# Finishing the last two tile pairs of a fused attention and FFN kernel in smaller parts, and GpSimd's power ahead of its negation

## What was changed

Pair 6 is handed over in two halves (tiles 0-1 and 2-3), and pair 7 as a half (tiles 0-1) and two single tiles. The second half of pair 6 is formed in bank `bank_o[1]`, and tiles 2 and 3 of pair 7 in `bank_q` and `bank_k`. Each part has its own semaphore count, its own add and power on GpSimd and its own store. ScalarE squares the first half of pair 6 one step earlier, ahead of the last `silu_chunk`. In phase A, GpSimd negates the means behind the power, on a semaphore of its own; VectorE waits for it before it overwrites the moments.

```diff
         def halves(m):
 
 
+            if isinstance(m, int) and m == NM - 2:
+                return [range(0, J), range(J, FK)]
             if isinstance(m, int) and m == NM - 1:
-                return [range(0, J), range(J, FK)]
+                return [range(0, J)] + [range(k, k + 1) for k in range(J, FK)]
             return [range(0, FK)]
 
+        def parts_before(m):
+
+            return m + 1 if isinstance(m, int) and m == NM - 1 else m
+
         def y_tile(m, u, k):
-            y_bank = bank_o[1] if k in halves(m)[-1] and len(halves(m)) > 1 else bank_y[u]
+            y_bank = bank_y[u]
+            if isinstance(m, int) and m == NM - 2 and k >= J:
+                y_bank = bank_o[1]
+            if isinstance(m, int) and m == NM - 1 and k >= J:
+                y_bank = (bank_q, bank_k)[k - J]
             return y_bank[:, k * D:(k + 1) * D]
...
-                for n, tiles_of_half in enumerate(halves(m)):
-                    sequences = len(tiles_of_half) // J
-                    sp.wait_ge(y_done, m + n + 1 + FREE)
-                    sp.dma_start(out_view[:, bass.ds(m * GB + n, sequences), :],
-                                 y_out[:, u, tiles_of_half[0]:tiles_of_half[-1] + 1].rearrange("p (b j) d -> p b (j d)", j=J)
-                                 ).then_inc(out_stored[u], 16)
+                for n, part in enumerate(halves(m)):
+                    sp.wait_ge(y_done, parts_before(m) + n + 1 + FREE)
+                    sequences = len(part) // J
+                    if sequences:
+                        sp.dma_start(out_view[:, bass.ds(m * GB + part[0] // J, sequences), :],
+                                     y_out[:, u, part[0]:part[-1] + 1].rearrange("p (b j) d -> p b (j d)", j=J)
+                                     ).then_inc(out_stored[u], 16)
+                    else:
+                        b, j = divmod(part[0], J)
+                        sp.dma_start(out_view[:, m * GB + b, j * D:(j + 1) * D],
+                                     y_out[:, u, part[0]]).then_inc(out_stored[u], 16)
 
...
                 nc.gpsimd.tensor_tensor(var_all[:, u, LN1], mv1[:, u, :, 1], eps_col[:, 0:J], ALU.add).then_inc(means_ready, 1)
-                nc.gpsimd.tensor_tensor(neg_mean[:, tiles(b)], mv1[:, u, :, 0], minus_one[:], ALU.mult).then_inc(means_ready, 1)
+
+            def negate_mean1(b, u):
+
+                if not runs(b, NB):
+                    return
+                nc.gpsimd.tensor_tensor(neg_mean[:, tiles(b)], mv1[:, u, :, 0], minus_one[:], ALU.mult).then_inc(neg_mean_ready, 1)
 
...
                 if runs(i + 5, NB):
-                    pool.wait_ge(means_ready, (i + 6) * 2)
+                    pool.wait_ge(means_ready, i + 6)
...
                 nc.gpsimd.tensor_tensor(rstd, var, minus_half[:, 0:var.shape[1]], ALU.pow).then_inc(rstd_ready, 1)
+                negate_mean1(i + 5, v)
...
-                    pool.wait_ge(ms_y_ready, m + n + 1)
+                    pool.wait_ge(ms_y_ready, parts_before(m) + n + 1)
                     nc.gpsimd.tensor_tensor(ve_y[:, u, at], ms_y[:, u, at], eps_col[:, at], ALU.add).then_inc(ve_y_done, 1)
-                    pool.wait_ge(ve_y_done, m + n + 1)
+                    pool.wait_ge(ve_y_done, parts_before(m) + n + 1)
                     nc.gpsimd.tensor_tensor(rs_y[:, u, at], ve_y[:, u, at], minus_half[:, at], ALU.pow).then_inc(rs_y_ready, 1)
...
-            def y_mean_squares(m, u):
+            def y_mean_squares(m, u, parts=None):
                 if not runs(m, NM):
                     return
                 for n, half in enumerate(halves(m)):
-                    act.wait_ge(y_ps, m + n + 1)
+                    if parts is not None and n not in parts:
+                        continue
+                    act.wait_ge(y_ps, parts_before(m) + n + 1)
                     for k in half:
                         last = nc.scalar.activation(square_y[:, u, k], y_tile(m, u, k), ACT.Square,
                                                     scale=MS_SCALE, accum_out=ms_y[:, u, k:k + 1])
                     last.then_inc(ms_y_ready, 1)
 
             def step_b(m, u):
-                y_mean_squares(m - 2, u)
+                early = isinstance(m, int) and m == NM - 1
+                y_mean_squares(m - 2, u, (1,) if isinstance(m, int) and m == NM else None)
                 silu_chunk(m, 0, (u * HC + 0) % 2)
                 silu_chunk(m, 1, (u * HC + 1) % 2)
                 xn2T_hi_out(m + 1, 1 - u)
+                if early:
+                    y_mean_squares(m - 1, 1 - u, (0,))
                 silu_chunk(m, 2, (u * HC + 2) % 2)
 
...
+                if isinstance(b, int) and b >= 2:
+                    dve.wait_ge(neg_mean_ready, b - 1)
                 for j in range(J):
                     last = nc.vector.bn_aggr(mv1[:, u, j], st1[:, u, j])
...
             def step_a(i, u):
                 if runs(i + 5, NB):
+                    dve.wait_ge(neg_mean_ready, i + 4)
                     dve.wait_ge(st1_done, i + 6)
...
-                    dve.wait_ge(rs_y_ready, m + n + 1)
+                    dve.wait_ge(rs_y_ready, parts_before(m) + n + 1)
...
                     for c in range(HC):
                         last = nc.tensor.matmul(y_tile(m, u, k), hid[:, u, c, k * P:(k + 1) * P], wdT[:, c],
                                                 start=(c == 0), stop=(c == HC - 1))
-                if any(tiles_of_step[-1] == half[-1] for half in halves(m)):
-                    last.then_inc(y_ps, 1)
+                    if any(k == half[-1] for half in halves(m)):
+                        last.then_inc(y_ps, 1)
```

More of the change, by code:

```diff
@@ L176, in sandwich_block @@
         rstd2_waited = sem("rstd2_waited")
+        neg_mean_ready = sem("neg_mean_ready")
         ln2_ready = sem("ln2_ready")
@@ L288, in _ @@
             store(NM - 1, 1)
-            sp.wait_ge(out_stored[0], 16 + 16 * NM // 2)
-            sp.wait_ge(out_stored[1], 16 + 16 * NM // 2 + 16)
+            sp.wait_ge(out_stored[0], 16 + 16 * (NM // 2 - 1 + len(halves(NM - 2))))
+            sp.wait_ge(out_stored[1], 16 + 16 * (NM // 2 - 1 + len(halves(NM - 1))))
         @block.gpsimd
```

## What the kernel has to compute

```python
x = L0_attn_x                                    # (16, 256, 128) float32
x = x + _layernorm(attn(_layernorm(x), Wq, bq, Wk, bk, Wv, bv))
x = x + _layernorm(ffn(_layernorm(x), w_gate, w_up, w_down))

attn: Q, K, V = x Wq^T + bq, x Wk^T + bk, x Wv^T + bv
      softmax(Q K^T / sqrt(128)) V
ffn:  (silu(x wg^T) * (x wu^T)) wd^T             # hidden size 384
```

## The kernel as it stood

| what | value |
|---|---|
| time, median of 3 runs | 119.67 us (119.29 to 119.79) |
| span of the profiled execution | 118.0 us |
| TensorE busy over the span | 109.1 us (92%) |
| TensorE busy from 12 to 64 us, and from 76 to 108 us | 51.54 of 52.00 us, 32.00 of 32.00 us |
| TensorE busy from 0 to 12 us, and from 108 to 118 us | 9.70 of 12.00 us, 4.04 of 10.00 us |
| VectorE, ScalarE, GpSimd busy over the span | 85.2, 83.9, 52.8 us |
| mean granted TensorE clock | 0.996 of full speed |
| end of the last y matmuls (start 109.19 us, 2.84 us long) | 112.03 us |

### One profiled run, no edit

How to read it: one execution, slowest core, us unless ns; L and a number is a source line. 1 busy time by engine, 2 the same in 40 slices (tenths; PEclk the granted TensorE clock), 3 DMA queues, 4 the chain that set the end, 5 groups by cost and what they waited for, 6 DMA issues and landing times.

```text
span 118.0 us, 2853 instructions
## 1 busy us (share of the span) xinstructions
PE 109.1 (92%) x744; PEld 98.0 (83%) x744; DVE 85.2 (72%) x294; ACT 83.9 (71%) x314; POOL 52.8 (45%) x123
## 2 busy tenths in 40 slices
PE   4799999999999999999999999999999999999900
PEld 4778899999999998988978779898989898989900
DVE  0499988887888898695797689677969696928070
ACT  4234697999999999997989998937373747472620
POOL 4364796366566663453535058943030303030450
PEclk9999999999999999999999999999999999999998
DMA  4699300000000000000000000002020202020232
GB/s 89 170 260 350 109 8 0 0 3 3 0 0 0 0 0 0 6 0 0 3 0 3 6 0 0 0 0 94 0 89 0 89 0 89 3 89 8 89 120 64
DMA packets 6157, 5.14 MB, mean 44 GB/s; under 512 B 768, under 2 KB 6144, under 8 KB 6144
## 3 DMA queue, kind: packets, MB, share of 16 engines
q1 hardware_dynamic: 5856, 4.85, 13.3%
q10 hardware_dynamic: 288, 0.13, 0.4%
HBM read 2.89 MB, written 2.10 MB: 42 GB/s over the span
## 4 chain that ended last, share of the span: by engine, by line
PE 78%; ACT 5%; DVE 5%; POOL 3%; issue 2%; DMA 2%; POOLq 1%; DVEq 0%
PE bank_o L903 10%; PE bank_p L949 9%; PE bank_o L949 7%; PE bank_k L879 6%; PE bank_v L866 6%; PE bank_q L860 5%; PE bank_p L892 5%; PE bank_q L935 5%; PE bank_v L935 5%; PE bank_s L879 4%; PE bank_s L935 4%; PE bank_k L935 4%; PE bank_t L849 3%; PE bank_t L922 3%; DMA x_sb<-in_L_attn_x 2%
## 5 line engine op out<-in xcount | busy, mean ns | idle before, releaser
L344 POOL TENSOR_TENSOR rstd_all<-var_all,minus_half 128x6 f32<-128x6 f32 (+1 forms) x24 | 28.4, 1185 | 6.3 <-ACT square_o L408 4.2
L903 PE MATMUL bank_o<-cv,pT 128*128 128x129 f32 x128 | 17.3, 278 | 0.1
L903 PEld LDWEIGHTS bank_o<-cv,pT 128*128 128x128 f32 x128 | 15.6, 191 | 0.7 <-ACT pT L446 0.3
L358 POOL TENSOR_TENSOR ve_y<-ms_y,eps_col 128x4 f32<-128x4 f32 (+1 forms) x9 | 1.8, 201 | 25.9 <-ACT square_y L493 25.9
L641 DVE TENSOR_TENSOR cv<-bank_v,wcv_bias 128x258 f32<-128x258 f32 x16 | 6.8, 425 | 8.4 <-PE bank_o L903 8.3
L419 ACT ACTIVATE square_x<-x_sb,neg_mean 128x128 f32<-128x128 f32 (+1 forms) x32 | 12.6, 407 | 0.3 <-DVE x_sb L650 0.3
L698 DVE SCALAR_TENSOR_TENSOR hid<-silu_g,bank_k 128x512 f32<-128x512 f32 x12 | 8.2, 685 | 5.9 <-ACT silu_g L485 5.8
L949 PEld LDWEIGHTS bank_p<-wdT,hid 128*128 128x128 f32 x96 | 11.7, 192 | 0.5
L949 PE MATMUL bank_p<-wdT,hid 128*128 128x128 f32 x96 | 12.0, 275 | 0.0
L949 PE MATMUL bank_o<-wdT,hid 128*128 128x128 f32 x96 | 11.9, 275 | 0.0
L949 PEld LDWEIGHTS bank_o<-wdT,hid 128*128 128x128 f32 x96 | 11.5, 192 | 0.3
(11 more groups left out here) (105 smaller groups left out, 282.5 us busy)
## 6 DMA issues: line engine op xcount, KB each, us to landing
out_x<-y_out SPq DMA_DIRECT2D x7, 256.0 KB, 2.1
x_sb<-in_L_attn_x SPq DMA_DIRECT2D x3, 512.0 KB, 7.0
x_sb<-in_L_attn_x SPq DMA_DIRECT2D x2, 128.0 KB, 2.8
x_sb<-in_L_attn_x SPq DMA_DIRECT2D x1, 256.0 KB, 3.2
out_x<-y_out SPq DMA_DIRECT2D x2, 128.0 KB, 2.7
wg_int<-in_L_ffn_w_gate SPq DMA_DIRECT2D x1, 192.0 KB, 7.8
wu_int<-in_L_ffn_w_up SPq DMA_DIRECT2D x1, 192.0 KB, 7.7
wd_int<-in_L_ffn_w_down SPq DMA_DIRECT2D x1, 192.0 KB, 7.6
```

The lines of the kernel that those rows point to most:

```text
L344: nc.gpsimd.tensor_tensor(rstd, var, minus_half[:, 0:var.shape[1]], ALU.pow).then_inc(rstd_ready, 1)
L903: last = nc.tensor.matmul(bank_o[u][:, j * (D + 1):(j + 1) * (D + 1)], pT[:, u, t, j * P:(j + 1) * P], cv[:, u, t, 1:D + 2], start=(t == 0 ...
```

## Expected

TensorE was taken to fill the middle, with GpSimd setting the pace after its last y matmul. The sum was 119.67 - 0.15 (start) + 0.05 (squares) - 0.05 - 0.3 (final wait) = about 119.2 us, range 118.6 to 119.8 us.

## Measured

The edit saved 0.64% of the run time.

| | kernel before | changed kernel |
|---|---|---|
| median of 20 runs each, side by side | 119.50 us | 118.83 us |
| ratio, 95% interval | 1 | 0.9936 (0.9916 to 0.9956) |
| span of the profiled execution | 118.0 us | 116.7 us |
| that execution's own time | not listed | 118.51 us |

The change is faster by 0.64%, or about 0.76 us. The two profiled spans differ by 1.3 us, which is more than the timed difference: single executions scatter by some tenths of a us. Where the time went is therefore read from stretches inside several traces, and how much from the timed ratios.

The account below looks back on a forecast made before the run.

Parts of the forecast that it names:

- The middle is full, only the ends count: Whole span: TensorE fills the middle, so the change can act only at the two ends, where engines hand on.
- The power first takes about 0.15 us off the start: Start: with the 0.16 us negation behind the first power, the whole later work should start about 0.15 us earlier.
- The early squares cost at most 0.05 us: Ahead of the last silu: pair 6's early squares fit almost wholly into ScalarE's 1.55 us idle time; 0.05 us allowed.
- GpSimd's part: Behind the last y matmul: GpSimd sets the pace, ending about 114.0 us against 113.79; last store issued within 0.1 us of before.
- The store behind the last `y_out`: End: the last store carries 64 KB instead of 128 KB behind fewer waiting bytes; 0.3 us off the 2.7 us final wait.
- The way to a slower end: End: five small add-and-power cycles queue on GpSimd, last store's latency stays; last power 0.5 us later, total about 120.1 us.

## Review

### Why the prediction was right, and which term was off

**The main cause** of the 0.64% is that pair 6, the second to last, is handed over and stored in two halves. With that alone put into the kernel before, together with the early squares and the new banks that go with it, the kernel took 0.9930 of the time before (0.9905 to 0.9956), or 0.84 us less. With everything else of the change and pair 6 left whole it took 0.9995 (0.9969 to 1.0020). In three traces with pair 6 whole, the stretch from the last y matmul to the end of the span is 5.97, 5.96 and 6.28 us; in five with pair 6 in halves it is 4.91 to 5.49 us. The new banks of pair 7 do not carry it by themselves, as the kernel with pair 6 whole has them too. The bank of pair 6's second half, its earlier squares and powers, and the split of its store were not tried apart, so which of them is needed stays open; the traces put most of the gain behind the last `y_out`, as told below.

**The forecast as a whole held.** It was 119.2 us from 119.67 us, a gain of 0.4%, with a range of 118.6 to 119.8 us; measured were 118.83 us and 0.64%. It put the greater part of its chance (0.56) on a change within 0.5%, and 0.37 on faster; the measured ratio lies somewhat beyond 0.5%.

**The middle is full, only the ends count.** Right. From the first `neg_part` to the last y matmul it is 102.11 us before and 102.01 us after, and 102.0 to 102.1 us in every other trace.

**The power first takes about 0.15 us off the start.** The step in the chain is right: the 0.16 us of the negation are gone from in front of the first `rstd_all`. What reaches TensorE fits the size, but the timed runs don't prove it. The first transposes start at 5.79 to 5.87 us in the five traces with the power first, and at 5.94 to 6.04 us in the three with the negation first, 0.14 us earlier in the mean. The five traces with the power first have `neg_part` at 9.58, 9.60, 9.71, 9.83 and 10.02 us, the three with the negation first at 9.83, 9.85 and 9.92 us: means of 9.75 and 9.87 us, 0.12 us apart. Timed alone it gave 0.9969 (0.9931 to 1.0006), so no gain at all is not excluded. The 0.34 us between the two main traces are in part chance, as the last section shows. One thing the prediction did not foresee: in four of the five traces with the power first, TensorE stood idle for at most 0.03 us ahead of these transposes. Its own work on the weights ended last there, so a still earlier power would hardly have started them sooner.

**The early squares cost at most 0.05 us.** Right. The last silu starts at 107.19 us, 0.08 us behind its matmul's end instead of 0.04 us, and TensorE runs on: it is busy for all 7.00 us from 102 to 109 us.

**GpSimd's part.** The prediction had GpSimd set the pace behind the last y matmul. Its numbers were right nearly to the digit. One column was put at 0.55 us, and took 0.55 us. GpSimd was to turn to pair 7 at 111.45 us and end its last power at 114.0 us. It did so at 110.99 and 113.52 us; with the 0.44 us by which the last y matmul came earlier, that is 111.43 and 113.96 us. The last `y_out` came 0.08 us closer to the last matmul, where "within 0.1 us" was said. In part that is luck. The prediction had GpSimd turn to pair 7 when it was done with pair 6, but it was done already at 110.62 us, and then stood idle for 0.37 us until ScalarE had squared the first half of pair 7. So the squares, and not the freed GpSimd, set when its work on pair 7 began.

**The store behind the last `y_out`.** This is the term that was mis-sized. The prediction took 0.3 us off the final wait, and laid it to 64 KB instead of 128 KB with fewer bytes ahead. In the traces the stretch from the last `y_out` to the end fell from 3.57 to 2.79 us, 0.78 us; with the halves of pair 6 alone it fell to 2.75 us, 0.82 us. Single executions scatter here: in the three traces with pair 6 whole the stretch is 3.19 to 3.90 us, in the five with halves 2.56 to 3.15 us, and the means, 3.55 and 2.87 us, are 0.69 us apart. With 0.7 us instead of 0.3 us the prediction's sum would have given a gain of about 0.85 us; measured were 0.76 us.

Over the engines' chain in front of it the halves alone gained only 0.04 us (2.36 us against 2.40 us from the last y matmul to the last `y_out`), so the gain lies behind `y_out`. The bytes ahead are what differs there; that they are the reason is an inference, as no run changed them without the computing in front of them. In the kernel before, the 256 KB store of pair 6 was issued at 113.09 us, and the last store went out behind a filled path. In halves the same bytes were issued in two stores, the second at 111.29 us.

The size of the last store, to which the prediction laid part of its 0.3 us, showed no gain: with pair 7 in halves, and so 128 KB in the last store, the kernel took 0.9863 (0.9782 to 0.9943), with the single tiles 0.9936. In their traces the single tile's final wait was 0.5 us shorter (1.2 us instead of 1.7 us), and its issue 0.8 us longer (1.12 us instead of 0.33 us).

A rule of the Trainium skill bears on this (Perfetto Trace Analysis, section DMA Optimizations): where the DMA engines are idle, splitting a transfer may let a part start sooner and the whole end sooner. The trace agrees for pair 6: its first half went out between 110.0 and 111.0 us, when the engines had nothing else to move (their share was 0.03 in the half microsecond before and 0.00 in the one behind). For the last two tiles no run shows such a gain.

**The way to a slower end**, five short cycles queueing on GpSimd, did not come about in the changed kernel. A queue of this kind appears where pair 6 is left whole and pair 7 keeps its single tiles: the last power ends at 114.43 us instead of 113.79 us, and the last `y_out` at 114.81 us instead of 114.43 us. With pair 6 in halves GpSimd has slack, and the last power of the two single tiles (113.52 us) ends only 0.2 us later than a power for both would (113.30 us, with pair 7 in halves).

**What stays open**: whether the single tiles of pair 7 cost time. Three pairs of kernels differ in them: with pair 6 in halves and the negation first (0.9930 without, 0.9951 with single tiles), with pair 6 whole and the power first (0.9969 and 0.9995), and with both parts of the rest of the change (0.9863 and 0.9936). The ratio is lower without single tiles in all three, but in each pair the intervals overlap. It is only likely.

### What to carry to other kernels

Look at the second to last piece, not only at the last: its large power and its large store stood in front of the last piece on GpSimd and on the way to memory, and halving them was worth about 0.8 us here. In the traces nearly all of it lies behind the last `y_out`, on the way to memory. Cutting the last piece itself finer showed no gain, and each part has its price: on GpSimd a power of one column takes 0.55 us where two take 0.70 us, and the issue of the last small store took 1 us and more. When two profiles differ by more than the timed runs do, read the difference by stretches in several traces before giving it to the change.

### What the runs showed of the hardware

**The last issue can stall.** The issue of an output store on SyncE took 0.33 to 0.43 us everywhere else in the eight traces. The last of two single-tile stores, issued 0.8 us behind the other, took 1.12 us in the changed kernel, 1.40 us with the negation back in front, and 1.00 us with pair 6 whole. With the power first as the only change, where the stores are those of the kernel before, it took 1.64 us:

```profile
114.13 1.64 SPq L279 DMA_DIRECT2D out_x<-y_out  x1
```

The kernel before issued the same store in 0.34 us, so the small size is not the only cause; what it is was not tried. The Trainium skill (Perfetto Trace Analysis, section DMA Instruction — HWDGE (DVE, Sync)) says that the profiled time of an issue includes the wait for the block that generates descriptors, and that the last descriptor of a store raises the semaphore only once the write before it is confirmed, which can take long where the target is HBM. No run here tells which part of an issue was the wait. The traces do show that the landing comes behind the bytes: with pair 7 in halves the bytes are out by 115.5 us, and SyncE waits for 1.7 us from the end of the issue, to about 116.0 us.

**The first matmuls are not equally fast in each execution.** The granted clock reads 1.00 in both traces in all stretches from 1.5 to 8 us, the upper of its two levels (2.4 GHz), yet the same two weight matmuls took 275 ns each in the kernel before and 422 ns with pair 6 whole. The matmul rows of the line in the kernel before (duration min/median/max, first and last start):

```profile
L806 PE MATMUL bank_s<-w_raw x2: 275/275/275, 4.7 to 4.8; 128*128 128x128 f32 x2
```

With pair 6 whole:

```profile
L829 PE MATMUL bank_s<-w_raw x2: 422/422/422, 4.8 to 5.0; 128*128 128x128 f32 x2
```

In that trace the matmuls stay long up to about 6.8 us, and TensorE's own work then leads the start: its first transposes of `xn` begin at 5.83 us and take 0.69 us for two, instead of 0.44 us, so `neg_part` starts at 10.02 us in spite of the earlier power. The five traces with the power first fall in line: where the two transposes took 0.44 us, `neg_part` starts at 9.58 and 9.60 us, where they took 0.57 us at 9.71 us, and where they took 0.69 us at 9.83 and 10.02 us. So the start alone scatters by 0.4 us, more than the change moves it. What decides when the matmuls become shorter, no run here shows.
